# One store semaphore per key slot, ScalarE's key/value blocks unrolled, and a plan of its own for the last attention turn

**Profiler page.** The page is one execution under the profiler, slowest core; times in us unless marked ns, Lnnn a source line. Parts: engine busy times, 40 slices in busy tenths (PEclk is TensorE's granted clock), DMA queues, the critical chain, the costliest instruction groups (busy, mean ns, idle before and its releaser), DMA issues.

```text
span 2422.4 us, 40379 instructions
## 1 busy us (share of the span) xinstructions
PE 2381.3 (98%) x12028; PEld 1999.1 (83%) x12028; DVE 1440.9 (59%) x3752; ACT 1626.7 (67%) x3213; POOL 573.8 (24%) x441
## 2 busy tenths in 40 slices
PE   8999999999999999999999999999999998899998
PEld 6888888888888888888888888888888876778886
DVE  5334666666666666666666666666666676842332
ACT  4223878787887878787878878787878774322211
POOL 3002313132231313131322313132313203400000
PEclk9999999999999999999999999999999999999999
DMA  7767433333242423332332424242323335421110
GB/s 262 277 216 290 136 105 114 101 108 128 88 160 82 147 82 134 100 116 98 110 126 90 160 78 152 79 138 96 121 95 112 122 102 158 136 86 35 52 35 18
DMA packets 110934, 293.43 MB, mean 121 GB/s; under 512 B 10784, under 2 KB 27680, under 8 KB 101600
## 3 DMA queue, kind: packets, MB, share of 16 engines
q1 hardware_dynamic: 110880, 292.73, 36.4%
HBM read 208.80 MB, written 88.08 MB: 123 GB/s over the span
## 4 chain that ended last, share of the span: by engine, by line
PE 90%; DVE 4%; DMA 2%; issue 2%; ACT 1%; SPq 1%; POOL 0%; DVEq 0%; POOLq 0%; ACTq 0%
PE b_ps L260 43%; PE b_sps L260 31%; PE b_tps L1502 10%; PE b_tps L1552 2%; PE b_ps L1552 2%; PE b_tps L260 1%; DVE c_sl L1242 1%; DMA c_sl<-in_s2p 1%; DVE c_pk L1263 1%; DMA b_xs<-xs_d 0%; DVE c_pk L1253 0%; DMA a_raw<-in_wkrT 0%; ACT b_sc L958 0%; ACT b_pt L979 0%; DMA b_kt<-k_d 0%
## 5 line engine op out<-in xcount | busy, mean ns | idle before, releaser
L1217 DVE TENSOR_TENSOR b_pt<-b_tps,b_pt 128x512 fp32r<-128x512 f32 (+3 forms) x768 | 427.0, 556 | 295.6 <-ACT b_pt L979 289.3
L979 ACT ACTIVATE b_pt<-b_tps 128x512 fp32r<-128x512 f32 (+3 forms) x768 | 369.4, 481 | 193.3 <-PE b_tps L1502 190.7
L260 PE MATMUL b_sps<-b_kt,b_qs 128*128 128x512 f32 (+4 forms) x2304 | 497.4, 343 | 0.4 <-DMA b_kt<-k_d 0.4
L260 PEld LDWEIGHTS b_sps<-b_kt,b_qs 128*128 128x128 f32 x2304 | 402.9, 188 | 55.9 <-issue 1.7
L964 ACT ACTIVATE b_sc<-b_sc,b_rinv 128x896 f32<-128x896 f32 (+7 forms) x512 | 396.8, 775 | 65.6 <-DVE b_rinv L1207 58.2
L260 PE MATMUL b_ps<-b_xs,b_wq 128*128 128x512 f32 x1536 | 440.8, 406 | 0.1
L260 PE MATMUL b_ps<-b_pt,b_vt 128*128 128x512 f32 x1584 | 436.1, 403 | 2.1 <-DVE b_ys L1228 1.5
L260 PE MATMUL b_ps<-b_wo,b_ot 128*128 128x512 f32 x1536 | 422.4, 405 | 1.2 <-DVE b_ys L1228 1.2
L958 ACT ACTIVATE b_sc<-b_sc,b_nmax 128x896 f32<-128x896 f32 (+7 forms) x512 | 395.4, 772 | 29.1 <-DVE b_nmax L1199 28.8
L1199 DVE CUSTOM_DVE_ANT_0 b_sc<-b_sps,b_mask 128x896 f32<-128x896 f32 (+7 forms) x512 | 386.8, 755 | 19.7 <-PE b_sps L260 19.7
L1502 PE MATMUL b_tps<-b_ident,b_sc 128*128 128x128 f32 x2304 | 374.0, 272 | 4.2 <-DVE b_pt L1217 4.2
(11 more groups left out here) (137 smaller groups left out, 2283.4 us busy)
## 6 DMA issues: line engine op xcount, KB each, us to landing
b_xs<-xs_d SPq DMA_DIRECT2D x32, 2048.0 KB, 9.0
b_ys<-y_d SPq DMA_DIRECT2D x128, 256.0 KB, 2.6
y_d<-b_ys SPq DMA_DIRECT2D x128, 256.0 KB, 2.8
k_d<-a_ks SPq DMA_DIRECT2D x32, 512.0 KB, 4.0
v_d<-a_vs SPq DMA_DIRECT2D x32, 512.0 KB, 3.0
b_kt<-k_d SPq DMA_DIRECT2D x64, 256.0 KB, 4.4
b_vt<-v_d SPq DMA_DIRECT2D x16, 1024.0 KB, 4.8
b_wraw<-in_wqT SPq DMA_DIRECT2D x64, 256.0 KB, 2.7
```

The costliest lines, as they stand in the source:

```text
L260: ins = nc.tensor.matmul(out, *every[n], start=(n == 0), stop=(n == len(every) - 1))
L979: nc.scalar.activation(pt[:, u % PT_UNITS, HI, 0:nj, h * P:(h + 1) * P], tps[n % 2][:, 0:nj], ACT.Copy)\
L1217: nc.vector.tensor_tensor(pt[:, u, LO, 0:nj, h * P:(h + 1) * P], tps[n % 2][:, 0:nj], pt[:, u, HI, 0:nj, h * P:(h + 1) * P], ALU.subtract) ...
```

**Old kernel.**

- median of 3 runs: 2422.88 us (2419.59 to 2423.49)
- profiled execution: 2424.2 us, span 2422.4 us, mean granted clock 0.995
- TensorE, matmuls: 2381.3 us busy (98%), 12028 instructions
- TensorE, weight loads: 1999.1 us (83%)
- ScalarE: 1626.7 us (67%)
- VectorE: 1440.9 us (59%)
- GpSimd: 573.8 us (24%)
- chain that ended last: TensorE 90%, VectorE 4%, DMA 2%, issue 2%, ScalarE 1%
- DMA: 293.43 MB, mean 121 GB/s

**Computes.**

```python
q   = rope(x @ Wq.T)                        # 32 heads of 128
k_r = rope(x @ Wkr.T)                       # 512 of the 1024 key columns
c   = x @ Wdk.T                             # 512 latents
k_c = c @ Wupk.T                            # the other 512 key columns
v   = c @ Wupv.T                            # 8 heads of 128
attn = softmax(causal(q @ k.T / sqrt(128)))  # 4 query heads share one k, v
x1  = layernorm(x + (attn @ v) @ Wo.T)
h   = silu(x1 @ W1.T) * (x1 @ W3.T)         # W1, W2, W3 unpacked from 4 bits
out = layernorm(x1 + h @ W2.T)
```

**Patch.** Three parts. (1) The one semaphore of the key stores becomes four, one for each slot, and ScalarE waits for its own slot only, where it waited for all four stores of the half block before. (2) ScalarE's blocks 1 and 2 of stage A are written out instead of looped, without two tiny copies, and 60 semaphore increments that nobody waits for (`placed`) stand ahead of ScalarE's program, so that its loop over the attention turns lies elsewhere in the instruction stream. (3) The last turn has its own plan: the parts of the loop's plan that aren't valid there (queries of a next turn) are dropped, attn @ v of tile 4 comes ahead of the output projection of tile 3 and attn @ v of tile 5 ahead of the projection of tile 4, and the room of steps 16 to 31 is 6 to 8 products, 12 in step 31.

In steps 16 to 31 the last turn of before does 9, 9, 11, 4, 8, 12, 4, 5, 7, 4, 11, 0, 13, 13, 4 and 0 products; with the change it does 6, 6, 6, 6, 7, 7, 7, 6, 7, 7, 7, 7, 7, 8, 8 and 12.

```diff
--- before.py
+++ after.py
@@ -91,6 +91,10 @@
 ROOM_FIRST = [12, 8, 7, 7, 7, 7, 7, 7, 7, 4, 3] + ROOM[11:]
 
 
+FILL_LAST = FILL[:16] + [FILL[19], FILL[17], FILL[22], FILL[21]]
+ROOM_LAST = ROOM[:16] + [6, 6, 6, 6, 7, 7, 7, 6, 7, 7, 7, 7, 7, 8, 8, 12]
+
+
 def part_of(step):
 
     return (step >= LAG) + (step >= 16) + (step >= 24)
@@ -167,11 +171,12 @@
 
 LOOP = Plan(FILL, ROOM)
 FIRST = Plan(FILL_FIRST, ROOM_FIRST)
+LAST_TURN = Plan(FILL_LAST, ROOM_LAST)
 DONE_AT = LOOP.done_at
 
 
 def plan_of(turn):
-    return FIRST if turn == "first" else LOOP
+    return {"first": FIRST, "last": LAST_TURN}.get(turn, LOOP)
 
 
 def last_jobs(plan):
@@ -393,7 +398,7 @@
         a_wkr_in = [sem(f"a_wkr_in{k}") for k in range(DC)]
         a_wkr_hi, a_wkr_lo = sem("a_wkr_hi"), [sem("a_wkr_lo0"), sem("a_wkr_lo1")]
         a_w_in = [sem(f"a_w_in{n}") for n in range(3)]
-        a_zeroed = sem("a_zeroed")
+        a_zeroed, placed = sem("a_zeroed"), sem("a_placed")
         WARM = 12
         a_tab_in, a_x_in = sem("a_tab_in"), sem("a_x_in")
         a_w_hi, a_w_lo, a_wd_lo = sem("a_w_hi"), sem("a_w_lo"), sem("a_wd_lo")
@@ -403,7 +408,8 @@
         a_part_hi = sem("a_part_hi")
         a_rope_t, a_rope_done = sem("a_rope_t"), sem("a_rope_done")
         a_kr_lo = sem("a_kr_lo")
-        a_k_out, a_xs_out, a_y_out = sem("a_k_out"), sem("a_xs_out"), sem("a_y_out")
+        a_k_out = [sem(f"a_k_out{n}") for n in range(4)]
+        a_xs_out, a_y_out = sem("a_xs_out"), sem("a_y_out")
         a_v_out = [sem("a_v_out0"), sem("a_v_out1")]
         tab_in, masked = sem("b_tab_in"), sem("b_masked")
         k_in, v_in, xs_in = sem("b_k_in"), sem("b_v_in"), sem("b_xs_in")
@@ -584,7 +590,7 @@
                 else:
                     sp.wait_ge(a_bank_free, GROUPS_A * t + NG + (n - 4) + 1 + a_FREE0)
                 sp.dma_start(k_d[(t // 2) * 2 + quad, part, :, :, bass.ds((t % 2) * TB, TB)],
-                             words(a_ks[:, n % 4])).then_inc(a_k_out, 16)
+                             words(a_ks[:, n % 4])).then_inc(a_k_out[n % 4], 16)
 
             def a_store_v(t, n):
                 sp.wait_ge(a_bank_free, GROUPS_A * t + VG + n + 1 + a_FREE0)
@@ -720,7 +726,8 @@
             sp.wait_ge(a_x_lo, END + a_XLO0)
             sp.wait_ge(a_w_lo, 1)
             sp.wait_ge(a_wd_lo, 2)
-            sp.wait_ge(a_k_out, 16 * 8 * 2 + a_OUT0)
+            for slot in range(4):
+                sp.wait_ge(a_k_out[slot], 16 * 2 * 2)
             load_k(0)
             for p in range(2):
                 sp.wait_ge(a_v_out[p], 16 * 4 * 2 + a_OUT0)
@@ -746,7 +753,8 @@
             load_y(0, 1)
             turn_of(0, "first")
             sp.wait_ge(a_xs_out, 16 * NBLK + a_OUT0)
-            sp.wait_ge(a_k_out, 16 * 8 * NBLK + a_OUT0)
+            for slot in range(4):
+                sp.wait_ge(a_k_out[slot], 16 * 2 * NBLK)
             for p in range(2):
                 sp.wait_ge(a_v_out[p], 16 * 4 * NBLK + a_OUT0)
             with sp.Fori(1, LAST) as it:
@@ -856,7 +864,6 @@
         @block.scalar
         def _(act):
             act.sem_inc(a_xs_out, a_OUT0)
-            act.sem_inc(a_k_out, a_OUT0)
             act.sem_inc(a_v_out[0], a_OUT0)
             act.sem_inc(a_v_out[1], a_OUT0)
             act.sem_inc(y_out[0], YO0)
@@ -868,13 +875,9 @@
                 nc.scalar.activation(w(HI), raw, ACT.Copy).then_inc(a_w_hi, 1)
 
             def a_x_split(t):
-                if type(t) is not int:
+                if t > 1:
                     act.wait_ge(a_xs_out, 16 * (t - 1) + a_OUT0)
-                    nc.scalar.copy(a_nop[:, 0:1], a_cosk[:, 0:1])
-                    act.wait_ge(a_x_in, 16 * t)
-                    nc.scalar.copy(a_nop[:, 1:2], a_cosk[:, 0:1])
-                else:
-                    act.wait_ge(a_x_in, 16 * t)
+                act.wait_ge(a_x_in, 16 * t)
                 nc.scalar.activation(a_xs[:, t % 2, HI], a_xraw[:], ACT.Copy).then_inc(a_x_hi, 1)
 
             def a_first_split():
@@ -893,17 +896,18 @@
                     nc.scalar.activation(a_cs[:, HI, m], a_bank[(CG + m) % a_RING], ACT.Copy).then_inc(a_part_hi, 1)
 
             def a_rope_hi(t):
-                act.wait_ge(a_k_out, 16 * 8 * t + a_OUT0)
                 if type(t) is int and t == 0:
                     act.wait_ge(a_wd_lo, 1)
                     act.wait_ge(a_w_lo, 1)
                 for n in range(4):
+                    if type(t) is not int or t:
+                        act.wait_ge(a_k_out[n], 16 * 2 * t)
                     act.wait_ge(a_rope_done, 4 * t + n + 1)
                     nc.scalar.activation(a_ks[:, n, HI], a_kf[:, n % 2], ACT.Copy).then_inc(a_part_hi, 1)
 
             def a_nope_hi(t):
-                act.wait_ge(a_k_out, 16 * (8 * t + 4) + a_OUT0)
                 for n in range(4):
+                    act.wait_ge(a_k_out[n], 16 * (2 * t + 1))
                     act.wait_ge(a_mm, a_count(t, NG + n) + a_MM0)
                     nc.scalar.activation(a_ks[:, n, HI], a_bank[(NG + n) % a_RING], ACT.Copy).then_inc(a_part_hi, 1)
 
@@ -934,7 +938,8 @@
             def hi_q(it, blk, h):
                 act.wait_ge(add_done, 8 * it + 4 * blk + h + 1 + ADD0)
                 if type(it) is int and it == 0 and blk == 1:
-                    act.wait_ge(a_k_out, 16 * 8 * NBLK + a_OUT0)
+                    for slot in range(4):
+                        act.wait_ge(a_k_out[slot], 16 * 2 * NBLK)
                 nc.scalar.activation(qs[:, blk, h, HI], qf[:], ACT.Copy).then_inc(q_hi, 1)
 
             def hi_wq(it, h):
@@ -1085,10 +1090,12 @@
                     if turn == "end" and step == WO7:
                         c_weights_hi(2)
 
+            for _ in range(60):
+                act.sem_inc(placed, 1)
             a_first_split()
             a_weight_hi(0)
             a_block_of(0, True)
-            with act.Fori(1, END) as t:
+            for t in range(1, END):
                 a_block_of(t, False)
             a_c_hi(END)
             hi_wq(0, 0)
```

**Effect.** Run time stayed within half a per cent, down by 0.34%.

The changed kernel takes 2414.45 us (median of 9, 2412.46 to 2420.27) where the kernel before takes 2423.22 us (9 runs beside it): 8.8 us less, ratio 0.9966, 95% interval 0.9956 to 0.9975. Its profiled execution is its fastest one, 2412.46 us with a span of 2410.7 us, and that of before (2424.2 us) is one of the slower ones, so the two traces differ by 11.7 us, more than the medians do.

A forecast was written before the change was run, and what follows sets the result against it. The prediction took TensorE to set the time in both places touched. Its terms, -7.8 us for the key/value stage, -4 us for the last turn and +1 us of costs, sum to -10.8 us: 2412 us, between 2405 and 2418.5 us.

The forecast's parts named there:

- Stage A: Block 0 of the key/value stage: TensorE's 5.1 us gap and about 2.7 us of lowered clock behind it vanish, -7.8 us.
- transfers that collide: Key/value stage, DMA engines 0.89 busy: earlier transfers may collide, +0.5 us.
- The last turn: Last attention turn: 5.4 us of TensorE waits and lowered clock, of which -4 us is counted, as some wait moves.
- What follows the last turn: Unpacking of the feed-forward weights: starts on signals of the last turn and moves with it.
- The fillers' start: 60 fillers ahead of ScalarE's first split: 0.03 us each, about 2 us, mostly hidden by a 1.81 us wait; +0.5 us.
- The moved loop: ScalarE's loop of attention turns: moving it is worth nothing, as TensorE is busy there without a gap.
- The strongest way to the other side: ScalarE's moved loop: instruction stall in each of 14 turns, over 1.5 us a turn, to about 2434 us; slower 0.04.

**Why the prediction was right, and what it had wrong on the way.**

The prediction was 2412 us (2405 to 2418.5), 10.8 us less than before; measured were 2414.45 us, 8.8 us less, and in a second session 2415.01 us, 7.0 us less than before. The main cause of the gain is the wait on the stores of the keys by slot: TensorE no longer stands idle for 5.1 us in stage A, the clock behind it stays up, and the first load of keys for the attention turns, which marks the end of stage A here, goes out at 174.6 us instead of 182.5 us, 7.9 us earlier. The last turn's plan is the smaller part in the traces. The gain is kept only because the fillers hold ScalarE's turn loop at a place where it fetches no instructions: without them the kernel takes 2420.93 us.

**Stage A.** Predicted: a gap of 5.1 us on TensorE and 2.7 us of lowered clock behind it both vanish, because TensorE's second group of values needs only slot 0, while the old wait was ended by the fourth slot's store. Right. ScalarE's evacuation moved from 47.83 to 39.87 us, TensorE's group from 49.30 to 44.25 us, the granted clock between 50 and 60 us from 0.73 (full clock is 2.4 GHz, the lower level 1.2 GHz) to 1.00, and the first key load from 182.5 to 174.6 us, 7.9 us. With the slot waits alone it came at 175.6 us, 6.9 us earlier. With all slots waited for in the changed kernel it came 5.9 us later, and the median rose by 3.8 us: the gap is ended by GpSimd's low part of the fourth slot and its store, at 48.46 us there and at 49.30 us before, and so it swallows what TensorE is late by (2.7 us of idle time there, 5.1 us before). A wait of that kind has no fixed price; what it costs depends on how early the engine arrives. The prediction also counted 0.5 us for transfers that collide in this stage. They cost nothing that the traces show: from 60 to 170 us TensorE is busy without a gap at a granted clock of 1.00 before and after, while the share of the DMA engines between 60 and 100 us rose from 0.86 to 0.91.

On the clock, the Trainium skill, "TensorE: Matmul & The Clock Gate" (The HAM clock gate), says that the array runs at 1.2 GHz after idling and at 2.4 GHz once it is busy, with no level between. The traces agree where 5.1 us of idling were followed by products at a granted clock of 0.73 over 10 us. They also show that an equal wait has no equal price: behind 3.3 us of waiting in the feed-forward stage one execution kept 1.00 and another fell to 0.87, which cost 2.7 us.

**The last turn.** Predicted: 5.4 us of waits and lowered clock, of which 4 us are won, since some wait moves. The mechanism held, the size is doubtful. The waits were 4.8 us (2.5 for the sums of y, 1.8 for transposed pieces, 0.5 for the output of tile 5), where the prediction had 3.9: it took one of three waits for transposed pieces, and its 2.7 for y holds 0.3 us that belong to the end turn and stayed. With the new plan 1.5 us of waits stayed or came (0.8 and 0.7). The stretch from the last load of keys to the 24 products of the end turn took 123.6, 122.1 and 122.0 us in three kernels with the loop's plan, and 119.6 to 120.7 us in five profiles with the new one: 2.4 us less on average. The 4.0 us between the profiles of before and of the changed kernel (123.6 and 119.6 us) hold some 1.5 us of lowered clock that the trace of before happened to have. Of the 2.4 us, 1 us is gone again in the average by the end of the kernel, within the spread of what follows. By the medians, putting the loop's plan back costs 5.0 us, but that is not shown to be the plan's: in its trace 2.9 us of that were lost at the very start, which the edit doesn't touch, and over its executions the granted clock is 0.9945 on average against 0.9955 in 19 of the changed kernel, an estimate of some 2 us over the span.

**What follows the last turn.** Predicted: the feed-forward stage moves with its signals and gives nothing back. Right but for the clock: its length was 407.6 us before and 409.3 us after, and its products, 1680 in both, kept TensorE busy for 382.1 and 384.8 us. One stretch at a granted clock of 0.87 alone took 2.7 us more. In a second profile of the changed kernel the length was 410.4 us, so 1 us up or down is the spread of one kernel.

**The fillers' start.** Predicted: 0.03 us each, some 2 us, mostly hidden behind a 1.81 us wait for the first input; +0.5 us. No row of the trace of before gives an increment's time, and this step was mis-sized. The 60 increments moved the table load from 1.19 to 5.45 us, 0.071 us each, and it follows them instead of overlapping the transfer, so the first split came at 6.75 instead of 4.28 us, 2.5 us late, and TensorE waited 1.8 us. The sum survived because TensorE caught up: before, it waited 1.0 us for the latents at 22.12 us, and after it started the same group at 22.49 us without a wait, 0.4 us late. Without fillers the first key load was 0.9 us earlier (173.7 us), with the fillers moved behind the first split 0.1 us (174.5 us). The medians show 1.9 us for that move. The intervals of these two overlap. Two of four profiles with the fillers at the head have a lowered clock behind the first products (0.93 and 0.87 over 26 us), two have none; whether the place of the fillers is the cause isn't settled, as TensorE's first products on zeros also ended about 1 us earlier in those two.

**The moved loop.** Predicted: worth nothing, since TensorE is busy without a gap in the turns. As a comparison with before this holds: between the first and last key load the traces take 1708.7 and 1707.2 us. As an account of what that part does it missed. Before and after, ScalarE's loop runs with no instruction fetch once its first pass is done. With the same kernel less the fillers, five packets a turn appear in the instruction queue (89 against 24 in all), ScalarE stalls 3.35 us a turn with one of the packets inside each stall, the turns take 10.4 us longer, and the kernel 6.5 us more. With the fillers behind ScalarE's first split instead, the queue has 24 packets and the turns take 1708.3 us, so it is the place and not the fillers as such. With the slot waits alone, whose few added and dropped instructions move the loop just as well, ScalarE stalls 4.4 us a turn with two of the five packets inside each stall, the turns take 19.3 us longer, and the kernel is 9.6 us slower than before, in spite of the 6.9 us won in stage A. The strongest way to the other side that the prediction named, a stall on instructions in each turn of ScalarE's loop, is what happens without the fillers; it was given a price of 1.5 us a turn, and measured 0.8 and 1.5 us (10.4 and 19.3 us over 13 turns). That the stall is a wait for one or two of the packets is read from their place inside it in all 13 passes of both kernels; how a stall of 3.35 or 4.4 us becomes 0.8 or 1.5 us on TensorE was followed in one turn only.

The Trainium skill, "Runtime: NRT & Kernel Launch" (Instruction fetch mechanics), tells that an engine other than TensorE holds 512 instructions in two blocks of 256, and that a taken branch to a target outside them forces a fetch that the engine waits for. An inference from it is that a loop of between 256 and 512 instructions is free of fetches at some places and not at others. The runs agree in kind: the traces record 320 instructions of ScalarE in a pass of the loop, which has no fetch at two places and five packets of 8 KB a turn at two others. Where the block edges lie was not measured, and only four places were seen, two free of fetches and two not.

So the sum came out close with one term hidden: two gains that were read from TensorE's waits, and a protection that no row of the trace of before could show, because its loop happened to lie well. That part of the hit is luck: the prediction gave the loop's place no value, and with the other parts of the change alone the kernel takes 2420.93 us, outside the stated range.

**What to carry to other kernels.**

When an engine waits on one counter for several stores, the wait ends with the slowest of them; look at which buffer the next instruction overwrites, and wait for that one alone. After any edit to an engine that runs a long loop, count the packets of the instruction queues and look for waits put down to "issue" at the loop's head: a change that is good by itself can come out slower because it moved the loop, and then the place has to be mended before the change is judged. Fillers for that are better put behind the first work of the engine, where it waits for a transfer anyway; here that gave 2412.6 us against 2414.45 us, with overlapping intervals.

**What the runs showed of the hardware.**

- A semaphore increment on ScalarE takes 0.071 us on average: 60 of them ahead of everything moved its table load from 1.19 to 5.45 us.
- A loop's place in ScalarE's instruction stream changes its time: no fetch and a turn of 111.2 or 111.3 us at two places; five packets in the instruction queue a turn and 3.35 or 4.4 us of stall at two others, where a turn was 0.8 and 1.5 us longer. One packet lay inside each stall of 3.35 us, two inside each of 4.4 us, and the other packets of the turn had no such stall beside them.
- The granted clock varies between executions behind equal waits: 24.6 or 27.3 us for the same 102 products. Two single traces can so differ by some us that the change had no part in: two of the changed kernel itself are 2410.7 and 2413.5 us long, and between before and after 11.7 us in the traces stand against 8.8 us in the medians.
- TensorE's first twelve products, on zeros, took 5.4 to 5.5 us in five profiles and 4.3 to 4.7 us in three, with the same instructions.
